# Weights handed over already transposed, in place of transposes on TensorE

### What is the reference?

```python
xn = _layernorm(x)
# recurrent branch: D_INNER = 2048 channels, 16 states each
xp = xn @ in_proj_w.T + in_proj_b
x1, x2 = jnp.split(xp, 2, axis=-1)
u = silu(causal_depthwise_conv4(x1) + conv_b)
h = dA * h + dB * u_t            # for every time step, 16 states a channel
y = einsum('bdn,dn->bd', h, C)
s = (y * silu(x2)) @ out_proj_w.T + out_proj_b
# feed-forward branch: HIDDEN = 3072, int32 weights scaled by 1/127
h = silu(xn @ wg.T) * (xn @ wu.T)
g = silu(h @ wd.T)
out = x + s * g
```

### Which lines change?

The host hands over the five weight matrices with every 128x128 block already transposed, in the order in which the kernel takes them, in the same types. `WStream.emit` is now the load alone, straight into the weight tile; the transposes, their evictions and the staging tiles are gone. A load now waits for the last matmul that read its weight tile, where it waited for the last transpose of its staging tile. F1 is split into a load and its matmuls: in the scan blocks the loads are issued at the block's start and after steps 5 and 11, the matmuls stand after steps 1, 6 and 12 (before: ahead of step 0, and after steps 6 and 12); in the second half of the sequence two loads are issued ahead and one after each unit. The weight tiles of E no longer share memory with those of F1.

```diff
     def emit(self, dram_ap, extra_load_waits=()):
         slot = self.k % 2
...
         ev_load = self.sch.op(
             "gpsimd",
-            (lambda stage, dram_ap: lambda e: e.dma_start(out=stage, in_=dram_ap))(
-                stage, dram_ap),
-            waits=[("st", self.ev_t[slot])] + list(extra_load_waits),
+            (lambda wst, dram_ap: lambda e: e.dma_start(out=wst, in_=dram_ap))(
+                wst, dram_ap),
+            waits=[("st", self.last_mm[slot])] + list(extra_load_waits),
             inc=ls, inck=16)
-        ev_t = None
-        ev_we = None
-        for g0 in range(0, self.nblk, 8):
...
-                ev_t = self.sch.op(
-                    "tensor",
-                    (lambda stage, bank, g0, j: lambda e: e.transpose(
...
-            ev_we = self.sch.op(
-                "scalar",
-                (lambda wst, bank, g0, nb: lambda e: e.activation(
...
-        return slot, "ss", ev_we, wst
+        return slot, ls, ev_load, wst
...
+        def emit_f1_load(u):
+            if f1_idx[0] >= len(f1_units):
+                return
+            mh, hi = f1_units[f1_idx[0]]
+            f1_idx[0] += 1
+            wnm, act = (("wgr", AF.Silu) if hi == 0 else ("wur", AF.Identity))
+            h = ws_f1.emit(dr[wnm][mh], extra_load_waits=f1_load_extra[0])
+            f1_load_extra[0] = []
+            f1_pending.append((mh, hi, act, h))
+
+        def emit_f1_mms(u, cb):
+            flush_hm()
+            if not f1_pending:
+                return
+            mh, hi, act, (slot, ts, ev_t, wst) = f1_pending.pop(0)
...
         for i in range(NI):
+            emit_f1_load(u)
             if i + 1 < NI:
                 emit_ip_slabs(i + 1)
-            emit_f1(u, 0, 1)
             for n in range(NST):
...
                 ev_dmm[(i, n)] = lastd
+                if n in (1, 6, 12):
+                    emit_f1_mms(u, 0)
+                if n in (5, 11):
+                    emit_f1_load(u)
                 if n % 2 == 1 and n <= 11 and i + 1 < NI:
                     emit_ip_piece(i + 1, n // 2)
                 if n == 9 and i + 1 < NI:
                     emit_conv(i + 1)
-                if n in (6, 12):
-                    emit_f1(u, 0, 1)
...
-                emit_f1(u, 1, 99)
+                emit_f1_load(u)
+                emit_f1_load(u)
+                while f1_pending or f1_idx[0] < len(f1_units):
+                    emit_f1_mms(u, 1)
+                    emit_f1_load(u)
+                flush_hm()
...
-    win = np.ascontiguousarray(np.asarray(L0_attn_in_proj_w, np.float32))
+    winr = np.ascontiguousarray(
+        np.asarray(L0_attn_in_proj_w, np.float32)
+        .reshape(32, 128, 8, 128).transpose(0, 3, 2, 1).reshape(32, 128, 1024))
...
```

More of the change, by code:

```diff
@@ L116, with __init__ @@
 class WStream:
-    def __init__(self, sch, lsem, pst, idmat, stage_ap_of, wstat_ap_of, nblk):
+    def __init__(self, sch, lsem, wstat_ap_of):
         self.sch = sch
         self.lsem = lsem
-        self.pst = pst
-        self.idmat = idmat
-        self.stage_ap_of = stage_ap_of
         self.wstat_ap_of = wstat_ap_of
-        self.nblk = nblk
         self.k = 0
-        self.ev_t = [0, 0]
         self.last_mm = [0, 0]
@@ L133, in emit @@
         ls = "%s%d" % (self.lsem, slot)
-        stage = self.stage_ap_of(slot)
         wst = self.wstat_ap_of(slot)
@@ L179, in build_nc @@
     dr["x"] = nc.dram_tensor("x", [BPC, S, D], F32, kind="ExternalInput")
[L180 to L184, removed]
+    dr["winr"] = nc.dram_tensor("winr", [32, 128, 1024], F32,
+                                kind="ExternalInput")
+    dr["woutr"] = nc.dram_tensor("woutr", [8, 128, 2048], F32,
+                                 kind="ExternalInput")
+    dr["wgr"] = nc.dram_tensor("wgr", [NH, 128, 1024], I32,
+                               kind="ExternalInput")
+    dr["wur"] = nc.dram_tensor("wur", [NH, 128, 1024], I32,
+                               kind="ExternalInput")
+    dr["wdr"] = nc.dram_tensor("wdr", [8, 128, 3072], I32,
+                               kind="ExternalInput")
     dr["b1r"] = nc.dram_tensor("b1r", [128, 32], F32, kind="ExternalInput")
@@ L282, in build_schedule @@
     idm = sb["idbs"][:]
[L283 to L294, removed]
+    ws_ip = WStream(sch, "qip",
+                    lambda s: bfa[:, 4096 + 1024 * s:4096 + 1024 * (s + 1)])
+    ws_f1 = WStream(sch, "qf",
+                    lambda s: bfa[:, 1024 * s:1024 * (s + 1)])
+    ws_e = WStream(sch, "qe",
+                   lambda s: bfa[:, 2048:4096] if s == 0 else bfa[:, 6144:8192])
+    ws_d = WStream(sch, "qd",
+                   lambda s: bfb[:, 4096 + 3072 * s:4096 + 3072 * (s + 1)])
     qs_all = 0
@@ L433, in flush_hm @@
                 ev_hm_prev[0] = ev_hm[mh]
[L435 to L441, removed]
-                sl = mh % 2
[L443 to L447, removed]
+        f1_pending = []
+        def emit_f1_load(u):
[12 more added lines that the diff above has]
+            mh, hi, act, (slot, ts, ev_t, wst) = f1_pending.pop(0)
+            if True:
+                sl = mh % 2
                 lastm = None
@@ L493, in emit_ip_slabs @@
                 st_.append(ws_ip.emit(
-                    dr["win"][128 * mrow:128 * (mrow + 1), :], extra_load_waits=ew))
+                    dr["winr"][mrow], extra_load_waits=ew))
             ip_state[i] = st_
@@ L668, in build_schedule @@
                 emit_ip_piece(i + 1, 7)
-        emit_f1(u, 0, 99)
+        while f1_pending:
+            emit_f1_mms(u, 0)
+        flush_hm()
         ev_b_end_v = ev_gate[NI - 1]
@@ L678, in build_schedule @@
                 h_guard[0] = ("st", ev_f2_mm_last)
-                f1_load_extra[0] = [("st", ev_emm_last)]
+                f1_load_extra[0] = []
                 g_guard[0] = ("sv", ev_g_done_v)
-                emit_f1(u, 1, 99)
+                emit_f1_load(u)
[3 more added lines that the diff above has]
+                    emit_f1_load(u)
+                flush_hm()
             ev_f1_all_hm = ev_hm_prev[0]
@@ L702, in build_schedule @@
             for m in range(8):
[L703 to L709, removed]
+                slot, ts, ev_t, wst = ws_e.emit(dr["woutr"][m])
                 lastm = None
@@ L799, in build_schedule @@
                 if mo <= 1:
-                    ew = [("sv", ev_f1_all_hm), ("qsx0", ev_xg_all0),
-                          ("st", ev_emm_last)]
+                    ew = [("st", ev_emm_last)]
                 slot, ts, ev_t, wst = ws_d.emit(
-                    dr["wd"][128 * mo:128 * (mo + 1), :], extra_load_waits=ew)
+                    dr["wdr"][mo], extra_load_waits=ew)
                 if mo > 0:
@@ L862 @@
     x = np.asarray(L0_attn_x, dtype=np.float32)
-    win = np.ascontiguousarray(np.asarray(L0_attn_in_proj_w, np.float32))
-    wout = np.ascontiguousarray(np.asarray(L0_attn_out_proj_w, np.float32))
-    wg = np.ascontiguousarray(np.asarray(L0_ffn_w_gate, np.int32))
-    wu = np.ascontiguousarray(np.asarray(L0_ffn_w_up, np.int32))
-    wd = np.ascontiguousarray(np.asarray(L0_ffn_w_down, np.int32))
+    winr = np.ascontiguousarray(
+        np.asarray(L0_attn_in_proj_w, np.float32)
+        .reshape(32, 128, 8, 128).transpose(0, 3, 2, 1).reshape(32, 128, 1024))
+    woutr = np.ascontiguousarray(
+        np.asarray(L0_attn_out_proj_w, np.float32)
+        .reshape(8, 128, 16, 128).transpose(0, 3, 2, 1).reshape(8, 128, 2048))
+    wgr = np.ascontiguousarray(
+        np.asarray(L0_ffn_w_gate, np.int32)
+        .reshape(24, 128, 8, 128).transpose(0, 3, 2, 1).reshape(24, 128, 1024))
+    wur = np.ascontiguousarray(
+        np.asarray(L0_ffn_w_up, np.int32)
+        .reshape(24, 128, 8, 128).transpose(0, 3, 2, 1).reshape(24, 128, 1024))
+    wdr = np.ascontiguousarray(
+        np.asarray(L0_ffn_w_down, np.int32)
+        .reshape(8, 128, 24, 128).transpose(0, 3, 2, 1).reshape(8, 128, 3072))
     b1r = np.ascontiguousarray(
@@ L899 @@
             "x": np.ascontiguousarray(x[BPC * c:BPC * (c + 1)]),
-            "win": win, "wout": wout, "wg": wg, "wu": wu, "wd": wd,
+            "winr": winr, "woutr": woutr, "wgr": wgr, "wur": wur, "wdr": wdr,
             "b1r": b1r, "convw": convw, "convb": convb, "alogr": alogr,
```

### What does the profiler show before the change?

How to read it: one execution, slowest core, us unless ns; L and a number is a source line. 1 busy time by engine, 2 the same in 40 slices (tenths; PEclk the granted TensorE clock), 3 DMA queues, 4 the chain that set the end, 5 groups by cost and what they waited for, 6 DMA issues and landing times.

```text
span 4329.8 us, 40605 instructions; the slowest of 8 cores (4304.6 to 4329.8 us)
## 1 busy us (share of the span) xinstructions
PE 2945.5 (68%) x14080; PEld 1304.3 (30%) x14080; DVE 2581.3 (60%) x1507; ACT 1166.2 (27%) x1575; POOL 169.3 (4%) x324
## 2 busy tenths in 40 slices
PE   3666676676666587767736767667667666877677
PEld 1222222222222243333322222222222223433333
DVE  2999999899899011000129999999998990100001
ACT  6222222222211223432362212222222212334323
POOL 0000000000000000000000000000000000000000
PEclk9888888878887889999968888888888878999999
DMA  3111111111100535332231111111111004353232
GB/s 97 25 20 20 30 20 20 30 20 20 30 15 10 122 64 146 47 51 53 49 113 25 20 25 25 20 20 30 20 20 29 15 10 122 64 151 47 48 53 69
DMA packets 84574, 196.07 MB, mean 45 GB/s; under 512 B 10272, under 2 KB 27040, under 8 KB 84384
## 3 DMA queue, kind: packets, MB, share of 16 engines
q0 software_dynamic: 46080, 109.07, 15.7%
q1 hardware_dynamic: 38304, 84.40, 5.8%
HBM read 268.93 MB, written 33.55 MB: 70 GB/s over the span
## 4 chain that ended last, share of the span: by engine, by line
PE 43%; issue 24%; DVE 18%; ACT 11%; DMA 2%; SPq 1%; DVEq 0%; ACTq 0%; POOLq 0%
DVE bfb L605 15%; PE ps_a L462 8%; PE ps_b L462 6%; PE ps_y L625 6%; ACT bfa L162 5%; PE ps_a L819 4%; PE ps_a L511 4%; PE ps_b L819 4%; PE ps_a L721 3%; PE ps_b L721 3%; PE ps_b L511 2%; DVE bfb L613 2%; ACT bfb L162 2%; PE ps_t L155 1%; PE ps_b L571 1%
## 5 line engine op out<-in xcount | busy, mean ns | idle before, releaser
L605 DVE TENSOR_TENSOR_SCAN bfb<-aa,bfb 128x2048 bf16<-128x2048 f32 x512 | 2262.0, 4418 | 163.1 <-PE ps_y L625 117.1
L625 PE MATMUL ps_y<-bfb 128*128 128x512 bf16 x2048 | 631.0, 443 | 645.5 <-DVE bfb L613 644.5
L462 PE MATMUL ps_a<-xnt,bfa 128*128 128x512 bf16 x1536 | 429.5, 430 | 246.7 <-ACT bfa L162 246.7
L761 DVE TENSOR_TENSOR bfb<-f32a,s_sb 128x1024 bf16<-128x1024 f32 x32 | 39.2, 1225 | 777.6 <-PE ps_t L155 592.4
L625 PEld LDWEIGHTS ps_y<-bfb 128*128 128x128 bf16 x2048 | 197.3, 106 | 1010.8 <-issue 876.3
L462 PE MATMUL ps_b<-xnt,bfa 128*128 128x512 bf16 x1536 | 373.1, 387 | 43.0 <-ACT bfa L162 43.0
L162 ACT ACTIVATE bfa<-ps_t 128x1024 bf16<-128x1024 bf16 x320 | 319.0, 1019 | 271.2 <-PE ps_t L155 267.3
L427 DVE TENSOR_TENSOR bfa<-s_sb 128x1024 bf16<-128x1024 bf16 x96 | 66.0, 688 | 516.2 <-ACT s_sb L475 516.2
L511 PE MATMUL ps_a<-xnt,bfa 128*128 128x512 bf16 x1024 | 332.7, 483 | 2.8 <-ACT bfb L532 1.4
L511 PE MATMUL ps_b<-xnt,bfa 128*128 128x512 bf16 x1024 | 292.5, 437 | 0.0
L462 PEld LDWEIGHTS ps_a<-xnt,bfa 128*128 128x128 bf16 x1536 | 151.5, 105 | 453.7 <-issue 338.8
(11 more groups left out here) (60 smaller groups left out, 1793.2 us busy)
## 6 DMA issues: line engine op xcount, KB each, us to landing
f32a<-x SPq DMA_DIRECT2D x64, 512.0 KB, 7.1
bfa<-wg POOLq DMA_DIRECT2D x96, 256.0 KB, 3.8
bfa<-wu POOLq DMA_DIRECT2D x96, 256.0 KB, 3.7
bfb<-wd POOLq DMA_DIRECT2D x32, 768.0 KB, 6.7
bfa<-win POOLq DMA_DIRECT2D x64, 256.0 KB, 5.8
xg_spill<-bfb SPq DMA_DIRECT2D x32, 512.0 KB, 2.6
bfa<-wout POOLq DMA_DIRECT2D x32, 512.0 KB, 5.9
bfb<-xg_spill SPq DMA_DIRECT2D x128, 128.0 KB, 5.7
```

Of the source, the lines that this page charges most:

```text
L462: (lambda wst, k, cb, p, psm: lambda e: e.matmul(psm[:, :], wst[:, 128 * k:128 * (k + 1)], xnt[:, 2048 * k + 1024 * cb + 512 * p: 2048 * k ...
L605: (lambda i, n, hs, uslot: lambda e: e.tensor_tensor_scan(hs, sb["aa"][:, 16 * i + n:16 * i + n + 1].broadcast_to([128, T]), uslot, 0.0, A ...
L625: (lambda n, pc, dg, hs: lambda e: e.matmul(ps["y"][:, 512 * pc:512 * (pc + 1)], dg, hs[:, 512 * pc:512 * (pc + 1)], start=(n == 0), stop= ...
```

### How fast was the old version?

| | before |
|---|---|
| time, median of 2 runs | 4407.64 us (4390.42 to 4424.86) |
| profiled execution: its own time / span of its slowest core | 4331.33 us / 4329.8 us |
| TensorE matmul busy | 2945.5 us (68%), 14080 instructions |
| TensorE weight load busy | 1304.3 us (30%) |
| VectorE busy | 2581.3 us (60%) |
| ScalarE busy | 1166.2 us (27%), 1575 instructions |
| DMA, mean rate | 45 GB/s |
| chain that ended last | PE 43%, issue 24%, DVE 18%, ACT 11%, DMA 2% |

### What did the forecast say?

TensorE's transpose, eviction, multiply chain bounds E, F1 and F2, VectorE's scan the scan stages; 165 + 100 + 30 + 105 = 400 us of 4331 leaves 4000 of the timed 4407, said as 3985, 8 in 10 between 3890 and 4070.

### Faster or slower?

Change in run time: -8.6%.

| | before | after |
|---|---|---|
| time, median | 4370.74 us (10 runs, 4329.2 to 4513.85) | 3985.56 us (11 runs, 3976.42 to 4119.07) |
| ratio after / before | | 0.9144, 95% interval 0.9096 to 0.9192 |
| span of the profiled execution | 4329.8 us | 3976.7 us |
| TensorE instructions | 14080 | 10752 |
| ScalarE busy | 1166.2 us | 774.0 us |

The kernel is 8.6% faster.

What follows compares the result with a forecast made beforehand.

Steps and rivals of the forecast that it cites:

- hand-overs not counted: Whole kernel: removed hand-overs are not all counted in the sum, so 3985 us is said in place of 4000.
- Output projection (E): Per weight tile 1.9 us of eviction wait and 1.2 us of transposes go; over 32 tiles, 100 us.
- Down projection (F2): Per tile 1.8 us of transposes and 1.0 of eviction wait go, some 2 us is newly exposed; net 30 us.
- Scan blocks: Scan waits 117.1 us for state matmuls; with F1 put after scan step 1, 105 us of it comes back.
- F1 of the second half: Gate/up projection: a unit falls from 5.64 to 3.9 us, load included; gain 1.7 x 96 units = 165 us.
- 0.5 us of hand-over: F1: estimated time added to a load's landing of 3.7 us, giving the 4.2 in the unit's time.
- loss of prefetch: F1: landings stretched from 3.7 to 12 us make a unit 8.1 us, 235 us lost, about 4400 us; slower: chance 0.02.

### Why was the prediction right, and where its sum was not?

The main cause is the hand-over of each weight tile: transposes on TensorE, then an eviction by ScalarE that stood behind the last result's eviction, and only then the matmuls. In F1 (gate and up projection, here that of a sequence's second half) this put 2.0 us of waiting before every 3.63 us of matmuls, and in the scan blocks it held up the matmuls that free the scans' buffers. It was mostly the wait that cost, not the work. With the transposes put back as spare work that nobody waits for, the changed kernel took 4003.5 us, only 27 of the 353 us between the spans of 4329.8 and 3976.7; the work counted most in the output projection E, 24 of its 90 us. With ScalarE's copies in the line and no transposes, the old kernel took 4463.5 us, no gain at all: its scan blocks stayed at 2590 us, and F1 became slower, since TensorE's granted clock fell there from 0.99 to 0.82. And with all transposes and evictions kept, but F1's done one unit ahead, the old kernel fell to 4214.8 us and its F1 stage from 272 to 217 us. Only for F1 was the order of the work changed by itself in this way.

Point by point:

- The forecast of 3985 us met the median of 3985.56 us more closely than its sum deserves. It took 400 us off an execution of 4331 and carried the share over to 4407 us, the median of two executions, with a little more for hand-overs not counted: a ratio of 3985 / 4407.64 = 0.904. More executions put the kernel before at a median of 4370.74 us and the ratio at 0.9144. The traces show 353 us of 4329.8, 8.2%. A gain read too large and a time before that lay too high cancelled; that the forecast met the median so closely is luck.
- Output projection (E), 100 us forecast from the eviction wait and the transposes per tile: 90 us. Right.
- Down projection (F2), net 30 us forecast, because the removed transposes had covered the way to the gate product's transposes: 32 us, and that new wait stands in the trace with 39.0 us for 15 of a sequence's 16 tiles. Right.
- Scan blocks, 105 us forecast: 84 us, the scan's wait for the state matmuls falling from 117.1 to 34.8 us. The mechanism was right (transposes, evictions and the F1 unit at the block's start were named), but the forecast leaned on moving the F1 unit after step 1. With the unit moved back ahead of step 0 the changed kernel took 3974.1 us, no more than 3976.7. The hand-overs did it.
- F1 of the second half is the term that failed: 165 us forecast, 95 measured. The step was that a load lands after 3.7 us, so that a unit takes (4.2 + 3.63) / 2 = 3.9 us, for all 96 units. In quiet stretches it holds: 3.97 us. The 0.5 us of hand-over in it came from no row; the chain shows 0.53 us from the last matmul to the load and 0.35 us from its landing to the next matmul, with a landing of 3.4 us. But 3.7 us was a median over the whole span, and the first 60 us of each F1 stage run beside output stores and re-reads of x, with the DMA engines 93% busy: there the loads landed after 8.8 us, the granted clock was 0.79, and a unit took 7.1 us. The forecast's own formula with that landing gives 6.5 us; the rest fits the lower clock, which was not tried by itself. The forecast named the loss of prefetch as the strongest way to no gain, by a landing that the change would stretch to 12 us. The landing did not grow: in this stretch of the kernel before it was 8.6 us already, and a unit took 6.0 us there. What was lost is the staging tile that had covered it, so in this stretch the change made F1 slower, and the 8.6 us could have been read before the change. With four weight tiles in place of two the kernel took 3872.8 us, and F1 173 and 169 us a sequence, all but pure matmul.
- Another 52 us came between the stages, for which the forecast had only the 15 us from its sum of 4000 to 3985. It made up for 52 of the 70 us that F1 fell short. About 21 us came at the starts of F2 and F1, where a first tile had also waited for its transposes and eviction. About 34 us came where E starts, and much of that has another source in the same change: E's tiles no longer share memory with F1's, so the first ones are loaded before the stage ahead has ended. From the start of F1's last matmul to that of E's first it was 9.6 us in the kernel before, which issued E's first load only after F1's last matmul (at 1933.88 us); it was 0.2 us in the kernel after, which issued that load 8.5 us ahead of it (at 1795.31 us). At the other start of E the store of the gated states, 2 us ahead of which the old kernel issued these loads, landed after 2.8 us in place of 9.2. No run tried this part by itself. Elsewhere between the stages some 3 us were lost.

On the DMA side, the Trainium skill, "DMA: Bandwidth & Descriptors", section "Queues, rings and completion order", says that each DMA engine takes turns between the queues for which it has work. The trace fits that: with four weight tiles in place of two, 15 loads in place of 8 were issued in the crowded 60 us, their queue moved 3.41 MB in place of 2.10 and the other one 9.96 MB in place of 12.59, and the re-read of x, on that other queue, landed after 19.6 us in place of 13.6, at nearly the same busy share (0.96 and 0.93).

### What carries over to other kernels?

When a chain alternates between engines (transpose, evict, multiply), first look whether the next tile's preparation can stand ahead of the current tile's matmuls: that alone gave 115 us here, with all the work kept. Where a change drops a staging buffer, work out its load pace with the landing time of the stretch in which it runs, not with the median of the whole span, and count the tiles that may be in flight: two gave 224 us, four 173. An engine's removed instructions are worth what they cost on the chain: here 3328 transposes with 248 us of listed busy time were worth 27 of the 353 us.

### What did the runs show of the hardware that was not expected?

- Taking work off TensorE made it slower. In F1 of the old kernel with ScalarE's copies but without transposes, the 2 us gap after each unit was as long as before, but empty; the granted clock was 0.83 in place of 1.00, a mean between the levels of 2.4 and 1.2 GHz, and in two units of three the 16 matmuls took 5.3 us in place of 3.63. The stage grew from 272 to 327 us. The Trainium skill, "TensorE: Matmul & The Clock Gate", section "What's actually happening", says: "the default state is throttled, and activity releases the throttle." The trace agrees: the stretch with transposes in the gap had 1.00, the one without them 0.83.
- With the spare transposes the scan blocks of the changed kernel took 2493.5 us in place of 2506, in spite of more work, and their mean granted clock was 0.84 in place of 0.81. That the clock is the reason is not shown; with the F1 unit moved back ahead of step 0 the blocks also took 2493 us, at a clock of 0.83.
- Eight 128x128 transposes took 0.45 us right behind matmuls and 0.61 us after a gap of 0.24 us, at a granted clock of 1.00: 0.056 to 0.076 us each, though each is listed with 0.22 us and more. Listed durations overlap, and the chain gives the price.
